# An eight-bit feed forward in the ninth of twelve blocks: two largest-value searches placed together, the token scaling on ScalarE, no clip and no separate cast

### Which function is being tuned?

```python
def quant_fp8(x):
    amax = jnp.max(jnp.abs(x)).astype(jnp.float32)
    scale = jnp.minimum(448.0 / jnp.maximum(amax, 1e-12), 448.0)
    x_fp8 = jnp.clip(x * scale, -448.0, 448.0).astype(jnp.float8_e4m3fn)
    return (x_fp8, 1.0 / scale)

def _L2_ffn_ref(input, weight, bias):          # input: layernorm(x), 1024 tokens x 256
    x2d = input.reshape(-1, weight.shape[1])
    w_fp8, w_scale = quant_fp8(weight)         # weight: 256 x 256
    x_fp8, x_scale = quant_fp8(x2d)
    acc = jnp.matmul(x_fp8.astype(jnp.float32), w_fp8.astype(jnp.float32).T)
    out2d = (acc * (x_scale * w_scale) + bias).astype(jnp.bfloat16)
    return out2d.reshape(*prev_shape[:-1], weight.shape[0]).astype(input.dtype)

x = x + _L2_ffn_ref(_layernorm(x, axis=-1), L2_ffn_weight, L2_ffn_bias)   # block 9 of 12
```

### Which lines change?

VectorE finds the row maxima of the weights and of the tokens one after the other, the latter from XN in two halves and no longer from XT. TensorE turns both, then spreads both. The tokens' scale is made first, and ScalarE multiplies the tokens by it in two halves of 512 tokens, out of XT into the work tile. VectorE meanwhile makes the weights' scale, scales and rounds the weights, and then rounds the tokens in the same two halves. The clips at +448 and -448 are gone. The first four output tiles wait for the first half of the tokens, the others for the second. The scaling of an output tile writes bfloat16 itself, so that the cast's instruction is gone.

```diff
@@ -3585,9 +3585,10 @@
 
 
 def l2_ffn(c):
+
     m = l2_ffn_memory(c)
     l2_ffn_pe(c, m)
-    turn_act(c, c.XT)
+    l2_ffn_act(c, m)
     l2_ffn_dve(c, m)
     leave_pool(c)
 
@@ -3599,12 +3600,12 @@
         r = Room()
         r.q, r.step = c.tmp(n), c.tmp(n)
         r.out = c.tmp(n // 2).bitcast(BF16)
-        r.part, r.sc, r.inv = c.tmp(1), c.tmp(1), c.tmp(1)
+        r.part, r.sc, r.inv = c.tmp(2), c.tmp(1), c.tmp(1)
         r.largest = largest_memory(c)
         m.work.append(r)
     m.w, m.x = (r.out.rearrange("p (c n) -> p c n", c=DC) for r in m.work)
     m.scale = c.tmp(1)
-    m.res = [(c.tmp(D), c.tmp(D // 2).bitcast(BF16)) for _ in range(2)]
+    m.res = [c.tmp(D // 2).bitcast(BF16) for _ in range(2)]
     return m
 
 
@@ -3612,55 +3613,87 @@
     pe, at, B = c.pe, c.at, c.banks
     turn_pe(c, c.XN, lambda t: c.normals[t])
     for i, r in enumerate(m.work):
-        largest_pe(c, r.largest, 4 + i, i)
+        largest_turn_pe(c, r.largest, 4 + i, i)
+    for i, r in enumerate(m.work):
+        largest_spread_pe(c, r.largest, 4 + i, i)
     for t in range(TILES):
-        pe.wait_ge(at("quantised", 1))
+        pe.wait_ge(at("quantised", 1 + t // 4))
         mm(pe, B[(6 + t) % 8][:, :D], [(m.x[:, k, t * P:(t + 1) * P], m.w[:, k, :]) for k in range(DC)]
            ).then_inc(*pe.did("output"))
 
 
+def l2_ffn_act(c, m):
+    a, at = c.act, c.at
+    x = m.work[1]
+    turn_act(c, c.XT)
+    a.wait_ge(at("scales", 1), a.last())
+    for h in range(2):
+        a.e.activation(x.q.rearrange("p (c n) -> p c n", c=DC)[:, :, h * HALF:(h + 1) * HALF], c.XT[:, :, h * HALF:(h + 1) * HALF],
+                       ACT.Copy, scale=x.sc).then_inc(*a.did("act_step"))
+
+
 def l2_ffn_dve(c, m):
     v, at, B = c.dve, c.at, c.banks
-
-    def quantise(x, call):
+    w, x = m.work
+
+    def largest_turn(call, parts):
         r = m.work[call]
-        absmax(v, r.part, x).then_inc(*v.did("dve_step"))
-        big = largest_dve(c, r.largest, r.part, 4 + call, call)
-        v.wait_ge(v.last())
-        v.e.tensor_scalar(r.sc, big, 1e-12, None, ALU.max).then_inc(*v.did("dve_step"))
+        v.wait_ge(v.last())
+        v.e.tensor_reduce(r.largest[0], parts, AX, ALU.max).then_inc(*v.did("row_maxima"))
+
+    def largest_line(call):
+        r = m.work[call]
+        v.wait_ge(at("maxima_turned", call))
+        v.e.tensor_reduce(r.largest[2][:, 0:1], B[4 + call][0:1, :P], AX, ALU.max).then_inc(*v.did("line_maximum"))
+
+    def scales(call):
+        r = m.work[call]
+        v.wait_ge(at("maximum_spread", call))
+        v.e.tensor_scalar(r.sc, B[4 + call][:, 256:257], 1e-12, None, ALU.max).then_inc(*v.did("dve_step"))
         v.wait_ge(v.last())
         v.e.reciprocal(r.sc, r.sc).then_inc(*v.did("dve_step"))
         v.wait_ge(v.last())
-        v.e.tensor_scalar(r.sc, r.sc, L2F_MAX, L2F_MAX, ALU.mult, ALU.min).then_inc(*v.did("dve_step"))
-        v.wait_ge(v.last())
+        v.e.tensor_scalar(r.sc, r.sc, L2F_MAX, L2F_MAX, ALU.mult, ALU.min).then_inc(*v.did("scales"))
+
+    def to_bits(q, step, out):
+
+        v.e.tensor_scalar(step.bitcast(U32), q.bitcast(U32), 0x7F800000, None, ALU.bitwise_and).then_inc(*v.did("dve_step"))
+        v.wait_ge(v.last())
+        v.e.tensor_scalar(step, step, 2.0 ** -6, 1.5 * 2.0 ** 20, ALU.max, ALU.mult).then_inc(*v.did("dve_step"))
+        v.wait_ge(v.last())
+        v.e.tensor_tensor(q, q, step, ALU.add).then_inc(*v.did("dve_step"))
+        v.wait_ge(v.last())
+        v.e.tensor_tensor(out, q, step, ALU.subtract).then_inc(*v.did("quantised"))
+
+    absmax(v, w.part[:, 0:1], c.w("w")).then_inc(*v.did("dve_step"))
+    largest_turn(0, w.part[:, 0:1])
+    v.wait_ge(c.normals[TILES - 1])
+    for h in range(2):
+        absmax(v, x.part[:, h:h + 1], c.xn_flat[:, h * NT:(h + 1) * NT]).then_inc(*v.did("dve_step"))
+    largest_turn(1, x.part)
+    for call in range(2):
+        largest_line(call)
+    for call in (1, 0):
+        scales(call)
+    v.wait_ge(v.last())
+    v.e.tensor_scalar(w.q, c.w("w"), w.sc, None, ALU.mult).then_inc(*v.did("dve_step"))
+    v.wait_ge(v.last())
+    to_bits(w.q, w.step, w.out)
+    for r in m.work:
         v.e.reciprocal(r.inv, r.sc).then_inc(*v.did("dve_step"))
-        v.e.tensor_scalar(r.q, x, r.sc, L2F_MAX, ALU.mult, ALU.min).then_inc(*v.did("dve_step"))
-        v.wait_ge(v.last())
-        v.e.tensor_scalar(r.q, r.q, -L2F_MAX, None, ALU.max).then_inc(*v.did("dve_step"))
-        v.wait_ge(v.last())
-        v.e.tensor_scalar(r.step.bitcast(U32), r.q.bitcast(U32), 0x7F800000, None, ALU.bitwise_and
-                          ).then_inc(*v.did("dve_step"))
-        v.wait_ge(v.last())
-        v.e.tensor_scalar(r.step, r.step, 2.0 ** -6, 1.5 * 2.0 ** 20, ALU.max, ALU.mult).then_inc(*v.did("dve_step"))
-        v.wait_ge(v.last())
-        v.e.tensor_tensor(r.q, r.q, r.step, ALU.add).then_inc(*v.did("dve_step"))
-        v.wait_ge(v.last())
-        v.e.tensor_tensor(r.out, r.q, r.step, ALU.subtract).then_inc(*v.did("quantised"))
-
-    quantise(c.w("w"), 0)
-    v.wait_ge(at("features", 3))
-    quantise(c.XT.rearrange("p c n -> p (c n)"), 1)
-    v.e.tensor_tensor(m.scale, m.work[0].inv, m.work[1].inv, ALU.mult).then_inc(*v.did("dve_step"))
     v.wait_ge(v.last())
+    v.e.tensor_tensor(m.scale, w.inv, x.inv, ALU.mult).then_inc(*v.did("dve_step"))
+    for h in range(2):
+        half = lambda a: a.rearrange("p (c n) -> p c n", c=DC)[:, :, h * HALF:(h + 1) * HALF]
+        v.wait_ge(at("act_step", h))
+        to_bits(half(x.q), half(x.step), half(x.out))
     for t in range(TILES):
-        y, yb = m.res[t % 2]
-        v.wait_ge(at("output", t), at("rounded", t - 2))
+        y = m.res[t % 2]
+        v.wait_ge(at("output", t), at("added", t - 2))
         v.e.scalar_tensor_tensor(out=y, in0=B[(6 + t) % 8][:, :D], scalar=m.scale, in1=c.w("bias"), op0=ALU.mult, op1=ALU.add
-                                 ).then_inc(*v.did("dve_step"))
-        v.wait_ge(v.last(), at("added", t - 2))
-        v.e.tensor_copy(yb, y).then_inc(*v.did("rounded"))
-        v.wait_ge(v.last())
-        v.e.tensor_tensor(c.X[:, t, :], yb, c.X[:, t, :], ALU.add).then_inc(*v.did("added"))
+                                 ).then_inc(*v.did("rounded"))
+        v.wait_ge(v.last())
+        v.e.tensor_tensor(c.X[:, t, :], y, c.X[:, t, :], ALU.add).then_inc(*v.did("added"))
         leave_tile_dve(c, t, [at("turned", 3)])
```

More of the change, by code:

```diff
@@ L3647, in quantise @@
-        v.wait_ge(v.last())
-        v.e.tensor_tensor(r.out, r.q, r.step, ALU.subtract).then_inc(*v.did("quantised"))
-    quantise(c.w("w"), 0)
-    v.wait_ge(at("features", 3))
-    quantise(c.XT.rearrange("p c n -> p (c n)"), 1)
-    v.e.tensor_tensor(m.scale, m.work[0].inv, m.work[1].inv, ALU.mult).then_inc(*v.did("dve_step"))
-    v.wait_ge(v.last())
-    for t in range(TILES):
-        y, yb = m.res[t % 2]
-        v.wait_ge(at("output", t), at("rounded", t - 2))
-        v.e.scalar_tensor_tensor(out=y, in0=B[(6 + t) % 8][:, :D], scalar=m.scale, in1=c.w("bias"), op0=ALU.mult, op1=ALU.add
-                                 ).then_inc(*v.did("dve_step"))
-        v.wait_ge(v.last(), at("added", t - 2))
-        v.e.tensor_copy(yb, y).then_inc(*v.did("rounded"))
-        v.wait_ge(v.last())
-        v.e.tensor_tensor(c.X[:, t, :], yb, c.X[:, t, :], ALU.add).then_inc(*v.did("added"))
+        v.e.tensor_scalar(step, step, 2.0 ** -6, 1.5 * 2.0 ** 20, ALU.max, ALU.mult).then_inc(*v.did("dve_step"))
@@ L3664, in l2_ffn_dve @@
+    for t in range(TILES):
+        y = m.res[t % 2]
+        v.wait_ge(at("output", t), at("added", t - 2))
+        v.e.scalar_tensor_tensor(out=y, in0=B[(6 + t) % 8][:, :D], scalar=m.scale, in1=c.w("bias"), op0=ALU.mult, op1=ALU.add
+                                 ).then_inc(*v.did("rounded"))
+        v.wait_ge(v.last())
+        v.e.tensor_tensor(c.X[:, t, :], y, c.X[:, t, :], ALU.add).then_inc(*v.did("added"))
         leave_tile_dve(c, t, [at("turned", 3)])
```

### What does the profiler show before the change?

The page is one execution under the profiler, slowest core; times in us unless marked ns, Lnnn a source line. Parts: engine busy times, 40 slices in busy tenths (PEclk is TensorE's granted clock), DMA queues, the critical chain, the costliest instruction groups (busy, mean ns, idle before and its releaser), DMA issues.

```text
span 3079.3 us, 45935 instructions
## 1 busy us (share of the span) xinstructions
PE 2580.6 (84%) x18425; PEld 1873.7 (61%) x18425; DVE 1764.3 (57%) x4183; ACT 1041.3 (34%) x2390; POOL 517.3 (17%) x532
## 2 busy tenths in 40 slices
PE   6999898899999788887479968999965888897794
PEld 3666656544488687554358858888833777764543
DVE  4555434476512587737741136766567777759846
ACT  2333211132210132213411115555440565624425
POOL 3222200000032100001120023233201333321000
PEclk8999997899999887897679979999986999998877
DMA  3001000222120132000077721111002111200000
GB/s 120 25 25 27 9 27 1 81 75 69 55 79 31 68 109 86 1 3 1 2 292 281 256 99 47 52 51 55 24 5 104 55 56 55 62 33 2 4 1 14
DMA packets 46725, 187.83 MB, mean 61 GB/s; under 512 B 6416, under 2 KB 20144, under 8 KB 42032
## 3 DMA queue, kind: packets, MB, share of 16 engines
q1 hardware_dynamic: 44976, 180.70, 17.2%
q0 software_dynamic: 1536, 4.20, 0.4%
HBM read 174.61 MB, written 9.18 MB: 60 GB/s over the span
## 4 chain that ended last, share of the span: by engine, by line
PE 66%; DVE 19%; ACT 7%; issue 5%; POOL 2%; DMA 1%; DVEq 0%; SPq 0%; POOLq 0%; ACTq 0%
PE bank L522 54%; PE bank L2998 2%; PE bank L532 1%; ACT weights L3027 1%; PE bank L662 1%; PE bank L980 1%; PE bank L2044 1%; DVE L_xattn_scratch L1987 1%; DVE L_xattn_scratch L1985 1%; PE bank L1298 1%; DVE stats L599 1%; PE bank L4061 1%; PE bank L3186 1%; ACT L_xattn_scratch L1029 1%; DVE L_xattn_parts L3384 1%
## 5 line engine op out<-in xcount | busy, mean ns | idle before, releaser
L522 PE MATMUL bank<-L_xattn_parts 128*128 128x258 f32 (+1 forms) x2304 | 414.7, 335 | 28.5 <-DVE L_xattn_parts L3384 12.8
L522 PEld LDWEIGHTS bank<-L_xattn_parts 128*128 128x128 f32 x2304 | 343.9, 193 | 83.5 <-issue 43.1
L3125 POOL TENSOR_SCALAR weights<-weights,L_xattn_scratch 128x257 f32<-128x257 f32 x256 | 234.4, 934 | 485.9 <-DVE L_xattn_scratch L3068 485.9
L522 PE MATMUL bank<-L_ffn_scratch,weights 128*128 128x512 f32 (+2 forms) x548 | 233.3, 585 | 0.0
L522 PE MATMUL bank<-L_ffn_scratch 128*128 128x128 f32 (+4 forms) x1396 | 211.5, 305 | 11.8 <-DVE L_ffn_scratch L3648 10.7
L522 PEld LDWEIGHTS bank<-L_ffn_scratch 128*128 128x128 f32 (+3 forms) x1396 | 177.0, 184 | 39.9 <-issue 17.3
L3027 ACT ACTIVATE weights<-bank,L_xattn_scratch 128x257 f32<-128x257 f32 x256 | 118.3, 473 | 200.6 <-DVE L_xattn_scratch L3063 200.5
L522 PE MATMUL bank<-weights,L_xattn_scratch 128*128 128x512 f32 (+2 forms) x420 | 173.1, 559 | 13.9 <-DVE L_xattn_scratch L1181 10.8
L522 PEld LDWEIGHTS bank<-L_ffn_scratch,weights 128*128 128x128 f32 (+1 forms) x548 | 103.9, 199 | 128.9 <-issue 128.5
L522 PE MATMUL bank<-L_ffn_more_parts,L_ffn_parts 128*128 128x512 f32 x768 | 176.5, 393 | 0.0
L522 PE MATMUL bank<-L_xattn_scratch 128*128 128x64 f32 (+3 forms) x928 | 154.1, 321 | 24.8 <-ACT L_xattn_scratch L1035 16.6
(11 more groups left out here) (509 smaller groups left out, 4879.2 us busy)
## 6 DMA issues: line engine op xcount, KB each, us to landing
L_ffn_scratch<-in_s_Wgu SPq DMA_DIRECT2D x23, 2144.0 KB, 8.3
L_xattn_scratch<-in_ctx SPq DMA_DIRECT2D x54, 579.0 KB, 3.7
weights<-in_s_eW SPq DMA_DIRECT2D x32, 512.0 KB, 3.8
L_xattn_scratch<-in_ctx_twice SPq DMA_DIRECT2D x22, 579.0 KB, 3.8
XN<-in_s_eW SPq DMA_DIRECT2D x32, 256.0 KB, 2.8
L_xattn_scratch<-in_ctx SPq DMA_DIRECT2D x32, 193.0 KB, 2.4
weights<-in_ctx_twice SPq DMA_DIRECT2D x10, 579.0 KB, 3.7
weights<-in_ctx SPq DMA_DIRECT2D x10, 579.0 KB, 3.7
```

The lines of the kernel that those rows point to most:

```text
L522: done = pe.e.matmul(out, lhsT=l, rhs=r, start=first and i == 0, stop=stop and i == n - 1)
L3125: g.e.tensor_scalar(p, p, total, None, ALU.mult).then_inc(*g.did("weights_divided"))
```

### How fast was the old version?

| what | value |
|---|---|
| median of three runs | 3081.41 us |
| the profiled execution's own time | 3080.59 us |
| its span in the trace | 3079.3 us |
| VectorE busy in the span | 1764.3 us (57%) |
| TensorE matmul busy in the span | 2580.6 us (84%) |
| VectorE busy from 2326 to 2354 us | 24.10 of 28.00 us |
| TensorE matmul busy from 2326 to 2354 us | 8.37 of 28.00 us, granted clock 0.58 |
| row maxima of the weights (L3569) to their scaling (L3637) | 2333.65 to 2336.66 us |
| row maxima of the tokens (L3569) to their scaling (L3637) | 2342.20 to 2344.62 us |
| first output tile's scaling on VectorE (L3658) | 2355.11 us |
| one output tile to the next on VectorE (L3658 to L3658) | 2355.11 to 2356.76 us |

### Faster or slower?

About level: a run takes 0.29% less time than it did.

The changed kernel took 3075.34 us, the median of 21 runs from 3062.39 to 3080.55 us; the kernel before, run beside it, 3082.11 us, the median of 21 runs from 3076.92 to 3090.57 us. The ratio is 0.9971 with a 95% interval from 0.9962 to 0.9981, so the change takes between 5.9 and 11.7 us off 3082 us; the two medians lie 6.8 us apart. The profiled execution took 3075.72 us with a span of 3074.4 us.

A forecast was written before the change was run, and what follows sets the result against it. VectorE's chain was taken to set the block's pace: about 5.3 us gained before the first output tile's scaling plus 2.6 us of casts sum to 7.9 us, giving 3073.5 us, range 3069.8 to 3077.5 us.

The forecast's parts named there:

- the theory that overlap alone had won the time: Changed block: gain is overlap through halves with TensorE and ScalarE; single VectorE instructions put back vanish in waits; no chance given.
- Two largest-value searches together save about 2.7 us: Row maxima to scaling: searches of 3.01 and 2.42 us, done together, take about 2.7 us, so about 2.7 us go.
- The clips 1.7 us: Clips of weights and tokens on VectorE: 0.43 and 1.23 us with their gaps leave the chain, 1.7 us.
- the token scaling 1.3 us: Scaling of the tokens moves from VectorE to ScalarE, hidden there, taking 1.3 us off VectorE's chain.
- the casts 2.6 us: Output tiles: eight casts of 0.29 us with their gaps leave, 0.33 us each, 2.6 us.
- The inverses and their product add 0.4 us: VectorE's chain before the first output tile: the inverses and their product are added, 0.4 us.
- The halves add 0.7 us: Tokens in halves on VectorE: scalar operations 0.75 us against 1.23, additions 1.2 against 2.29, adding about 0.7 us in all.
- the vanished wait of 0.70 us: VectorE's wait for the first output tile goes, 0.70 us off the chain.
- ScalarE is done 1.4 us before VectorE has finished the weights: ScalarE's two token halves, 1.04 us each, end about 1.4 us before VectorE finishes the weights, so the move is hidden.
- The feared loss in the following block: Next block: TensorE granted a lower clock for longer, some 10 us lost, making 3083.5 us; no separate chance given.

### Why was the prediction right, and which steps were off?

The forecast was 3073.5 us, 7.9 us less than before, on the ground that VectorE's chain sets the length of this block. The measured median is 3075.34 us against 3082.11 us for the kernel before in the same sessions, 6.8 us less, and the ratio's interval means 5.9 to 11.7 us less. The sum of the forecast can be judged finely only on the block itself, which lost 8.21 us.

**The main cause.** The block became 8.21 us shorter, 37.40 to 29.19 us between the first reduction and the start of the next block, because 8.2 us of instructions and waits left VectorE's chain, which sets its pace. VectorE was busy for 32.18 us of the block before and for 26.93 us after, so 5.25 us of the loss are its work and 2.96 us its gaps and waits. Four parts were put back, each alone. With the eight casts back, the tiles took 2.63 us more. With the clips back, the block took 1.63 us more, and 1.91 us without the 0.28 us that its searches were shorter, at a higher granted TensorE clock. With the tokens scaled on VectorE, it took 1.55 us more. With the searches one after the other, it took 3.06 us more: 2.23 us for the searches and 0.85 us for the newly exposed ScalarE account for it. None of the four was absorbed in waits, so the theory that overlap alone had won the time falls. The halves and the earlier start of the output tiles were not put back alone; their size is read from the traces before and after.

**Two largest-value searches together save about 2.7 us: held, but placing them together is not all of it.** The forecast counted the pair at 2.7 us, one round trip to TensorE and the second scale's three small steps, in place of 3.01 and 2.42 us. The traces show 2.67 us for the pair, 2.76 us less than before. With the searches one after the other they took 4.90 us, so placing them together is 2.23 us of the gain. The other 0.5 us are two copies of 0.19 us, left out because the scale's first step reads TensorE's bank itself, and two inverses of 0.08 us that moved behind the weights' rounding.

**The clips 1.7 us, the token scaling 1.3 us, the casts 2.6 us: held.** The traces show 1.73, 1.30 and 2.62 us between the kernel before and the changed one. Put back in halves, the clips and the scaling cost 0.2 us more each than in one piece: two clips of half the tokens take 2 x 0.69 us where the one clip of all took 1.23 us.

**The inverses and their product add 0.4 us: close.** They take 0.33 us, between the weights' rounding and the tokens'.

**The halves add 0.7 us, about as much as the vanished wait of 0.70 us gives back: the first held, the second was too small.** The four rounding steps on the tokens took 7.06 us before, from 2347.19 to the product of the inverses at 2354.25 us, and 7.71 us in halves, 0.65 us more; the forecast's own prices make 0.76 us. Before, the first output tile's scaling started only 0.86 us after that product's start, with the product itself and the 0.70 us wait for TensorE in between; in the changed kernel it follows the rounding directly, as TensorE has made the first four tiles during the second half's rounding. So the two together took 0.21 us off, where the forecast had them cancel. One term that the forecast had at nothing is the row maxima of the tokens in two halves, 0.06 us more than in one piece.

The prices inside the halves were not those of the forecast. A scalar operation on half the tokens took 0.69 us, not the 0.75 us taken from a row of another block, which is what a scaling by a per-partition scalar (a factor of its own for each of the 128 partitions) took when it was put back on VectorE; half an addition took 1.23 us, not 1.2 us. So steps with one tensor input cost 2 x 0.69 against 1.23 us, steps with two 2 x 1.23 against 2.29 us. The Trainium skill, page "VectorE: DVE Perf Modes", section "The perf-mode tier table", has float32 tensor_scalar at 2x and float32 tensor_tensor at 1x; the trace agrees, with 0.69 against 1.23 us for the same 1,024 elements. A half is a view of two pieces of 512 elements, and it kept the pace of the whole tile: 512 elements in one piece took 0.43 us, 2,048 took 1.23 us. The same page of the Trainium skill, section "The TRN2 errata", says that a fixed part is paid once per instruction, by a large tile once and by small tiles each; the 0.15 us by which 2 x 0.69 exceeds 1.23 us agree.

**ScalarE is done 1.4 us before VectorE has finished the weights: it was 0.67 us.** ScalarE's two halves ended at 2343.02 us, the weights' rounding at 2343.69 us, and VectorE asked for the first half at 2343.94 us. The tokens' scale was ready at 2340.34 us, but ScalarE started at 2340.83 us, together with the weights' scaling. Its wait is on the second count of the scales' semaphore (the counter by which VectorE tells that a scale is made), and the tokens' scale, made first, is the first count; so making it first gains nothing. Each half also took 1.10 us and not 1.04 us. This costs no time as long as the weights' rounding covers it, and ScalarE's instruction is not in the chain of waits of this block. With the searches apart nothing covered it, and VectorE stood 0.77 us.

**The feared loss in the following block did not come.** The forecast had named a lower clock there as the way to a slower kernel, at some 10 us. The granted clock of that block's first 40 us was 0.71 before and 0.76 after, and the block took 358.61 us before and 358.25 us after. In the four kernels with one part put back it took between 359.13 and 360.13 us.

**The rest of the program moves by some microseconds from trace to trace, and what sets that stays open.** The span less the block is 3041.9 us before, 3045.2 us after, and 3040.5 to 3044.9 us in the four others, with the same code outside the block. The 3.3 us between the first two lie almost wholly in the fourth block of the program, some 950 us ahead of the changed one: it took 341.39 us before and 344.81 us after. The long form does not belong to the change: with the searches apart that block took 341.49 us, with another part put back 344.52 to 344.87 us. The block just ahead of the changed one took 95.8 to 95.9 us in three of these six traces and 93.3 to 94.0 us in the other three. So the measured 5.9 to 11.7 us agree with the 8.2 us of the block and can't be read more finely.

### What carries over to other kernels?

Where one engine works through a block almost without a pause, count the instructions that leave its chain from start to start: here the sum, 7.9 us, came within 0.3 us of the block's loss, and each part of 1.3 to 2.7 us within 0.1 us of its own. Two short chains that each wait for another engine's answer cost little more than one when they are placed side by side, here 2.67 against 4.90 us. What lies between a scale and its use can hide work moved to an idle engine, as the weights' rounding hid ScalarE's scaling; with the searches apart 0.77 us of it showed. When a value is made early for another engine, look which count of the semaphore that engine waits for. Where the gain is a few tenths of a per cent of a long program, the length of the block in the trace tells the parts apart where the whole time, with runs 18 us apart, can't.

### What did the hardware show that was not expected?

TensorE's clock reached a chain of VectorE's through matmuls of a few tenths of a microsecond. Where TensorE's granted clock was 0.50 of full speed, its lower level of 1.2 GHz, in the six microseconds of the searches, they took 5.76 us from the first reduction to the weights' scaling, and 5.75 us with the tokens scaled on VectorE. With the casts or the clips put back the clock averaged 0.78 there, and they took 5.52 and 5.48 us. The turn of the tokens' 128 maxima alone was 0.37 us at the lower clock and 0.27 us at the higher one. None of these edits touched that part of the kernel, so up to 0.3 us of such a block's length can come with the clock alone. What TensorE did before was the same: in the changed kernel and in that with the casts back its clock was 0.97 in the 12 us ahead of the block and, after it had stood 1.99 us, 0.50 in the 2 us in which it began to turn the tokens. With the casts back the clock then rose to 1.00, the 2.4 GHz level, for some 3 us, and in the changed kernel it stayed at 0.50; why is not shown.

An output tile's scaling with a bias took 0.47 to 0.48 us whether it wrote float32 or bfloat16, so that the cast cost VectorE 0.33 us a tile only for being an instruction of its own.
